# Seven sweeps over a 5120 x 5120 matrix: no block kept, centred weights, sums copied inside a normalisation, later self products

**Profiler page.** The page is one execution under the profiler, slowest core; times in us unless marked ns, Lnnn a source line. Parts: engine busy times, 40 slices in busy tenths (PEclk is TensorE's granted clock), DMA queues, the critical chain, the costliest instruction groups (busy, mean ns, idle before and its releaser), DMA issues.

```text
span 1354.3 us, 15352 instructions
## 1 busy us (share of the span) xinstructions
PE 1318.2 (97%) x6512; PEld 525.6 (39%) x6512; DVE 468.2 (35%) x705; ACT 450.6 (33%) x373; POOL 50.6 (4%) x55
## 2 busy tenths in 40 slices
PE   7999999999999989999999999999998999999996
PEld 4343444433333323444334443344432444443332
DVE  6777677753232222100111100322111523221433
ACT  1121221111434566655466554455563000000000
POOL 0000000010000000000000000000000000000011
PEclk9999999999999989999999999999999999999999
DMA  9999999999999837788578777678867777758996
GB/s 379 421 421 421 421 421 421 421 421 421 421 421 376 294 129 289 282 276 284 196 282 288 271 278 249 215 265 284 294 215 271 269 254 248 265 202 335 420 420 274
DMA packets 65124, 431.17 MB, mean 318 GB/s; under 512 B 12193, under 2 KB 12449, under 8 KB 12961
## 3 DMA queue, kind: packets, MB, share of 16 engines
q1 hardware_dynamic: 59200, 428.63, 82.9%
q10 hardware_dynamic: 5856, 1.56, 0.5%
HBM read 428.86 MB, written 1.31 MB: 318 GB/s over the span
## 4 chain that ended last, share of the span: by engine, by line
PE 88%; DMA 8%; issue 1%; DVE 1%; SPq 1%; ACT 0%; POOL 0%; POOLq 0%; DVEq 0%
PE acc L535 40%; PE acc_next L524 25%; PE acc_next L535 17%; DMA slot<-in_A_transposed 6%; PE transposed L509 2%; PE nat L550 2%; DMA slot<-in_A_natural 2%; SPq L402 1%; PE transposed L573 0%; ACT slot L435 0%; PE transposed L562 0%; POOL row_rstd L458 0%; DVE acc_sb L689 0%; DVE work L594 0%; DVE work L593 0%
## 5 line engine op out<-in xcount | busy, mean ns | idle before, releaser
L535 PE MATMUL acc<-slot,features 128*64 128x512 f32 x2720 | 628.4, 598 | 19.1 <-DMA slot<-in_A_transposed 9.0
L435 ACT ACTIVATE slot<-slot 128x2048 f32<-128x2048 f32 x210 | 395.4, 1906 | 379.6 <-DMA slot<-in_A_transposed 174.5
L524 PE MATMUL acc_next<-slot,features 128*128 128x512 f32 x792 | 346.7, 595 | 0.0
L535 PEld LDWEIGHTS acc<-slot,features 128*64 128x64 f32 x2720 | 190.8, 137 | 376.2 <-issue 333.5
L535 PE MATMUL acc_next<-slot,features 128*64 128x512 f32 x1144 | 267.7, 593 | 1.8 <-DVE partial L709 1.8
L524 PEld LDWEIGHTS acc_next<-slot,features 128*128 128x128 f32 x792 | 148.3, 190 | 184.8 <-issue 178.4
L689 DVE TENSOR_TENSOR acc_sb<-acc,partial 128x512 f32<-128x512 f32 x47 | 32.5, 692 | 452.9 <-issue 207.0
L607 DVE TENSOR_REDUCE rowsums_then_x3T<-slot 128x4 f32<-128x2048 f32 x81 | 180.3, 2280 | 6.9 <-DMA slot<-in_A_natural 6.1
L535 PEld LDWEIGHTS acc_next<-slot,features 128*64 128x64 f32 x1144 | 84.3, 137 | 156.1 <-issue 154.7
L423 ACT ACTIVATE partial<-transposed 128x512 f32<-128x512 f32 x76 | 44.6, 593 | 210.0 <-PE transposed L509 210.0
L691 DVE COPY acc_sb<-acc 128x512 f32<-128x512 f32 x23 | 15.9, 691 | 248.2 <-PE acc L535 205.4
(11 more groups left out here) (54 smaller groups left out, 229.9 us busy)
## 6 DMA issues: line engine op xcount, KB each, us to landing
slot<-in_A_transposed SPq DMA_DIRECT2D x325, 1024.0 KB, 6.8
slot<-in_A_natural SPq DMA_DIRECT2D x81, 1024.0 KB, 26.4
partial<-in_xT SPq DMA_DIRECT2D x2, 640.0 KB, 5.5
out<-features ACTq DMA_DIRECT2D x10, 128.0 KB, 15.4
slot<-in_x SPq DMA_DIRECT2D x1, 1024.0 KB, 8.0
weights_sb<-in_weights SPq DMA_DIRECT2D x2, 128.0 KB, 3.1
slot<-in_x SPq DMA_DIRECT2D x1, 256.0 KB, 8.3
vectors_sb<-in_vecs ACTq DMA_DIRECT2D x1, 160.0 KB, 5.0
```

The lines of the kernel that those rows point to most:

```text
L435: nc.scalar.activation(slot_sb[bufs[dst]["slot"]][:], source[:], ACT.Square).then_inc(squares_done, 1)
L524: last = nc.tensor.matmul(bank[:], feats[:, st["J"] * TC + q, low:low + 2, :].rearrange("p b d -> p (b d)"), a[:, q, :], start=NEXT in fir ...
L535: last = nc.tensor.matmul(bank[half, :], x_op[:, st["J"] * TC + q, :], a[:, q, :], start=part in first and q < 2, stop=ends_here and q >= 2)
```

**Timings so far.**

| what | before |
| --- | --- |
| time, median of 3 (lowest to highest) | 1354.98 us (1354.08 to 1355.98) |
| the profiled execution: its time, its span | 1356.2 us, 1354.3 us |
| PE busy | 1318.2 us, 97% |
| DVE, ACT busy | 468.2 us, 450.6 us |
| DMA moved | 431.17 MB, mean 318 GB/s |
| loads of A: transposed, natural | 325 and 81 blocks of 1 MB |
| mean granted TensorE clock | 0.996 |

**Task.**

```python
x = ln(x + gnn0(x))   # e = x + scaled x @ W_u or W_i;  h = A @ (A.T @ e);  ln(h)*gamma + beta + x
x = ln(x + gnn1(x))   # w = A * A;  three times: y = (w @ y) @ W.T + b
x = ln(x + gnn2(x))   # 1 - 0.1*x - 0.01*sum(x * (A @ x))
x = ln(x + gnn3(x))   # concat(x, (A @ x) / (rowsum(A) + 1)) @ W.T
```

**Change tried.** It does four things. The diagonal blocks are no longer held: each sweep from 2 on loads its own again, and their squares are made in place. The weights of sweeps 4 and 6 (and the bias b2) are centred once at the start, so that the norms of these sweeps leave out the row mean; in sweep 4 residual and bias are added ahead of the product. Where the next step's sums are complete early, their copy (`copy_sums`, the old code of lines 679 to 710 moved into a function) is issued between the variance and the wait for its root. Of the ten products of x3 with W_SELF three stay in sweep 5, and seven stand in sweep 6.

```diff
@@ plan()
-    kept_bufs = {r: early[r, r] for r in EARLY if r in EARLY[r]}
...
-                kept = i == j
-                if kept:
-                    if i not in kept_bufs:
-                        kept_bufs[i] = load(s, i, j)
-                    own = kept_bufs[i]
-                elif s == 1 and (i, j) in early:
+                if s == 1 and (i, j) in early:
                     own = early[i, j]
                 else:
                     own = load(s, i, j)
...
-                    if this_w and (kept or not next_w):
+                    if this_w and not next_w and j in shared:
@@ layers_kernel()
+    gap_steps = {k + 1 for k, ms in project_after.items() if k + 1 < len(steps) and max(needs(steps[k + 1]), needs(steps[k])) < min(ms)}
...
-    self_at = [(project_at[X3_FIRST + c + 2], project_at[X3_FIRST + c + 2] + 2) for c in range(NC - 3)]
-    behind = project_at[X3_FIRST + NC - 2]
-    self_at += [(behind + 4, behind + 6), (behind + 9, behind + 11), (project_at[X3_FIRST + NC], project_at[X3_FIRST + NC + 1])]
+    self_at = [(c, project_at[X3_FIRST + c + 2], project_at[X3_FIRST + c + 2] + 2) for c in range(3)]
+    for n, cs in ((X3_FIRST + NC, (9, 8)), (X3_FIRST + NC + 2, (7, 3)), (X3_FIRST + NC + 4, (6, 5)), (X3_FIRST + NC + 6, (4,))):
+        q = ends[n, THIS][0]
+        self_at += [(c, q + 1 + 4 * e, q + 3 + 4 * e) for e, c in enumerate(cs)]
@@ VectorE
+            def spread(meanwhile=None):
                 link(V.tensor_tensor(h2[:], h1[:], h1[:], ALU.mult))
                 norms[0] += 1
                 link(V.tensor_reduce(s4[:], h2[:], AX.X, ALU.add))
                 V.tensor_scalar(v4[:], s4[:], D * EPS, None, ALU.add).then_inc(var_ready, 1)
+                if meanwhile is not None:
+                    copy_sums(meanwhile)
                 dve.wait_ge(rstd_ready, norms[0])
...
@@ finish(n), sweep 4 and sweep 6
+                if s == 4:
+                    link(V.tensor_tensor(h0[:], feat[RESIDUAL[s]][:, rows, :], vec4(V_B2), ALU.add))
...
-                    link(V.tensor_tensor(h0[:], src, vec4(V_B2), ALU.add))
-                    link(V.tensor_tensor(h0[:], h0[:], feat[RESIDUAL[s]][:, rows, :], ALU.add))
-                    centre(h0[:])
+                    link(V.tensor_tensor(h1[:], src, h0[:], ALU.add))
+                    spread(meanwhile)
...
-                    link(V.tensor_tensor(h0[:], h0[:], dst, ALU.add))
-                    centre(h0[:])
+                    link(V.tensor_tensor(h1[:], h0[:], dst, ALU.add))
+                    spread(meanwhile)
@@ before the steps
+            centred = slice(W_L1_2, W_NEIGH + 1)
+            link(V.tensor_reduce(s4[:, 0:3], w_sb[:, centred, :], AX.X, ALU.add))
+            link(V.scalar_tensor_tensor(w_sb[:, centred, :], s4[:, 0:3].unsqueeze(2).to_broadcast([P, 3, D]), -1.0 / D,
+                                        w_sb[:, centred, :], ALU.mult, ALU.add))
...
-                    finish(m)
+                    finish(m, meanwhile=k + 1 if k + 1 in gap_steps else None)
```

More of the change, by code:

```diff
@@ L253, in layers_kernel @@
         project_after.setdefault(k, []).append(n)
+    gap_steps = {k + 1 for k, ms in project_after.items() if k + 1 < len(steps) and max(needs(steps[k + 1]), needs(steps[k])) < min(ms)}
     project_at = {n: k for k, ns in project_after.items() for n in ns}
-    self_at = [(project_at[X3_FIRST + c + 2], project_at[X3_FIRST + c + 2] + 2) for c in range(NC - 3)]
-    behind = project_at[X3_FIRST + NC - 2]
-    self_at += [(behind + 4, behind + 6), (behind + 9, behind + 11), (project_at[X3_FIRST + NC], project_at[X3_FIRST + NC + 1])]
-    self_turned = {t: c for c, (t, _) in enumerate(self_at)}
-    self_multiplied = {p: c for c, (_, p) in enumerate(self_at)}
+    self_at = [(c, project_at[X3_FIRST + c + 2], project_at[X3_FIRST + c + 2] + 2) for c in range(3)]
+    for n, cs in ((X3_FIRST + NC, (9, 8)), (X3_FIRST + NC + 2, (7, 3)), (X3_FIRST + NC + 4, (6, 5)), (X3_FIRST + NC + 6, (4,))):
+        q = ends[n, THIS][0]
+        self_at += [(c, q + 1 + 4 * e, q + 3 + 4 * e) for e, c in enumerate(cs)]
+    self_turned = {t: (e, c) for e, (c, t, _) in enumerate(self_at)}
+    self_multiplied = {p: (e, c) for e, (c, _, p) in enumerate(self_at)}
     this_end = {ends[n, THIS][1]: n for n in range(n_chunks)}
@@ L554, in _ @@
                 if k in self_turned:
-                    c = self_turned[k]
+                    e, c = self_turned[k]
                     pe.wait_ge(x_ready, X3_FIRST + c + 1)
                     known = max(known, X3_FIRST + c + 1)
-                    if c >= 1:
-                        pe.wait_ge(x3T_copied, c)
+                    if e >= 1:
+                        pe.wait_ge(x3T_copied, e)
                     for q in range(TC):
@@ L565, in _ @@
                 if k in self_multiplied:
[L567 to L570, removed]
+                    e, c = self_multiplied[k]
+                    pe.wait_ge(x3T_copied, e + 1)
+                    if e >= 1:
+                        pe.wait_ge(self_added, e)
                     for q in range(TC):
@@ L588, in _, with centre @@
             V = nc.vector
-            def centre(src):
+            def centre(src, meanwhile=None):
                 link(V.tensor_reduce(s4[:], src, AX.X, ALU.add))
                 link(V.scalar_tensor_tensor(h1[:], bcast4(s4[:]), -1.0 / D, src, ALU.mult, ALU.add))
+                spread(meanwhile)
+            def spread(meanwhile=None):
                 link(V.tensor_tensor(h2[:], h1[:], h1[:], ALU.mult))
@@ L652, in _ @@
[L652 to L669, removed]
@@ L670, in _, with copy_sums @@
[L670 to L678, removed]
+            copied = set()
+            def copy_sums(k):
+                if k in copied:
+                    return
+                copied.add(k)
+                n = steps[k]["n"]
+                s = steps[k]["sweep"]
@@ L710, in _, with sum_rows, finish @@
                     ins.then_inc(partial_saved, 1)
+            def sum_rows(st):
+                b = bufs[st["buf"]]
+                dve.wait_ge(slot_loaded[b["slot"]], 16 * b["loads"])
+                V.tensor_reduce(rowsum[:, st["I"], st["J"] * TC:(st["J"] + 1) * TC], slot_sb[b["slot"]][:], AX.X, ALU.add).then_inc(rowsums_done, 1)
+            def finish(n, meanwhile=None):
+                s = n // NC
+                i = row_chunk(n)
+                rows = slice(i * TC, (i + 1) * TC)
+                src = nat[n % 2][:, 0]
+                dst = feat[OPERAND[s + 1]][:, rows, :]
+                if s == 4:
+                    link(V.tensor_tensor(h0[:], feat[RESIDUAL[s]][:, rows, :], vec4(V_B2), ALU.add))
+                if s == 5:
+                    x2 = feat[RESIDUAL[s]][:, rows, :]
+                    link(V.tensor_scalar(h2[:], x2, 0.9, 1.0, ALU.mult, ALU.add))
+                dve.wait_ge(projected, n + 1)
+                if s == 0:
+                    last = V.tensor_copy(dst, src)
+                elif s == 1:
+                    centre(src)
+                    link(normed(h0[:]))
+                    link(V.tensor_tensor(h0[:], h0[:], vec4(V_GAMMA), ALU.mult))
+                    link(V.tensor_tensor(h0[:], h0[:], vec4(V_BETA), ALU.add))
+                    link(V.scalar_tensor_tensor(h0[:], feat[RESIDUAL[s]][:, rows, :], 2.0, h0[:], ALU.mult, ALU.add))
+                    centre(h0[:])
+                    last = normed(dst)
+                elif s in (2, 3):
+                    last = V.tensor_tensor(dst, src, vec4(V_B0 + s - 2), ALU.add)
+                elif s == 4:
+                    link(V.tensor_tensor(h1[:], src, h0[:], ALU.add))
+                    spread(meanwhile)
+                    last = normed(dst)
+                elif s == 5:
+                    link(V.tensor_tensor(h0[:], src, x2, ALU.mult))
+                    link(V.tensor_reduce(s4[:], h0[:], AX.X, ALU.add))
+                    link(V.scalar_tensor_tensor(h0[:], bcast4(s4[:]), -0.01, h2[:], ALU.mult, ALU.add))
+                    centre(h0[:], meanwhile)
+                    last = normed(dst)
+                else:
+                    link(V.tensor_tensor(h0[:], src, bcast4(rdeg[:, rows]), ALU.mult))
+                    link(V.tensor_tensor(h1[:], h0[:], dst, ALU.add))
+                    spread(meanwhile)
+                    last = normed(dst)
+                last.then_inc(x_ready, 1)
+                dve.wait_ge(x_ready, n + 1)
@@ new lines, in _ @@
+            dve.wait_ge(inputs_loaded, 16 * N_INPUTS)
+            link(V.tensor_tensor(pp_sb[:], par_sb[:, 0:4:2], par_sb[:, 1:4:2], ALU.mult))
+            UT = USERS // P
+            link(V.tensor_scalar(dg_sb[:, 0:UT], dg_sb[:, 0:UT], pp_sb[:, 0:1], None, ALU.mult))
+            link(V.tensor_scalar(dg_sb[:, UT:NT], dg_sb[:, UT:NT], pp_sb[:, 1:2], None, ALU.mult))
+            dve.wait_ge(x_loaded, 32)
+            for g, tiles in enumerate(E_GROUPS):
+                rows = slice(tiles[0], tiles[-1] + 1)
```

(30 more changed lines are left out.)

**Outcome.** The kernel now needs 1.6% less time.

The changed kernel took 1333.65 us (median of 4, 1333.3 to 1333.83), the kernel before beside it 1354.53 us: 20.9 us less, a ratio of 0.9843 (95% interval 0.9829 to 0.9857). The forecast was 1336 us, between 1328 and 1346.

What follows compares the result with a forecast made beforehand. TensorE, busy 1318.2 of 1354.3 us, was taken to bound the kernel, so only idle and lower-clock time could be won. Savings of 14 + 4 + 1 = 19 us gave 1336 us, between 1328 and 1346.

Steps and rivals of the forecast that it cites:

- 4.9 us of wait: Turn from sweep 1 to 2: TensorE's longest wait, with every slot held and DMA at 0 GB/s, goes; 4.9 us.
- 2 us of lower clock: Behind the wait at the turn to sweep 2: time lost at clock 0.50, with the recovery, is won; 2 us.
- 5.4 us of waits for squares: Turn to sweep 5: ten more rotating slots let loads and squares run ahead, so these waits go; 5.4 us.
- The 1.8 us early in sweep 4: TensorE's wait for a saved partial sum, counted among the savings from ten more rotating slots; 1.8 us.
- The price of 52 MB more: Some 50 more loads fall into sweeps 2 to 5, where the DMA was busy about three quarters or half the time.
- The feared 25 us of loads in sweep 6: Strongest opposing case: DMA can't fill 18 slots ahead, ten more blocks come in sweep 6; about 1366 us, slower 0.05.
- The moved products: Some 8 us of TensorE's work moves into sweep 6, where it waits for data, and fills 4.1 us of waits.
- The last norm: At the very end of the kernel: the norm loses two operations of 0.42 us, about 0.9 us.

**Why the prediction was right in its sum, and which step missed.**

**The main cause.** Of the 20.9 us, some 13.5 came from the slots that no longer hold diagonal blocks. With the ten blocks held again, and all else changed, the kernel took 1347.0 us instead of 1333.65, and the whole loss fell on the two turns between sweeps, 8.0 us from sweep 1 to 2 and 5.6 us from sweep 4 to 5. With only five blocks held it took 1333.76 us, and with none held but the diagonal squares in slots of their own 1333.6 us. So eight rotating slots were too few there, and thirteen are enough (between the two nothing was run). At the first turn, in the order of loads and uses of the kernel before, the block of row 9 and column 8 had to take the slot of a block whose last use was the step right ahead of its own first use; every other load of that sweep had a lead of seven steps or more. TensorE stood still for 4.9 us until that load had landed. At the second turn the squares of sweep 4 take slots as well: five blocks of row 0 had to take slots that came free only four steps ahead of their squares, and load, square and matmul of a block ran one behind the other, 8.85 us a round in the kernel with the blocks held. With five blocks held the same blocks have nine steps or more.

**The waits at the turns.** The forecast took off 4.9 us of wait, 2 us of lower clock and 5.4 us of waits for squares, 12.3 us in all; 13.4 us by the medians and 13.7 us by the traces came back with the blocks held, and between the traces of before and after each turn gave about 7.0 us. The first was sized well: behind the wait of 4.9 us, TensorE worked for 4.0 us at a granted clock of 0.50, which loses 2.0 us. The second was too small, 5.4 against 7.0 us, since the matmuls that start afresh after each wait also take longer (about 1.95 us a block against 1.72 us without a stop; six such blocks give an estimate of 1.4 us). The 0.50 is the lower of the clock's two levels, 1.2 of 2.4 GHz; it came while TensorE stood still, and the full clock came back after those 4.0 us of work. The Trainium skill's page "TensorE: Matmul & The Clock Gate" (Part 1: The HAM clock gate) says that the clock is halved unless activity releases it; this case's trace agrees with the half.

**The 1.8 us early in sweep 4: the step that missed.** The forecast put this wait, for a saved partial sum, down to the ten more slots. With the ten blocks held it did not come back. It came back at 0.9 us when the sums were copied after the norm again (1335.17 us, 1.5 us slower in all). The waits of the kernel before say so already: they name VectorE's copy as the releaser, not a load, and the copy stood behind a norm of several operations while the sum was ready. The two parts of the change that act on VectorE removed it, half each: two operations less in the norm let the copy start 0.9 us earlier, and the copy within the norm gave the other 0.9 us. The size was right, the cause was not.

**The price of 52 MB more.** The forecast held that the 50 more loads fall where the DMA had room, and that in sweep 6 ten blocks loaded ahead stand in for ten held. That was right: the kernel with the blocks held ran sweeps 2 to 4, and sweeps 5 and 6, in the same time as the changed one, its projections 13.66 to 13.67 us behind through all of the last two sweeps. The feared 25 us of loads in sweep 6 did not come: after the last projection of sweep 5 the changed kernel and the one with the blocks held both still issue 42 loads of A, 44.4 MB. Late in sweep 6 the DMA moves 420 GB/s in the kernel before and in the changed one; in the 30 us ahead of sweep 6, where it had moved 168 GB/s, it now moves 247 GB/s. The Trainium skill's page "DMA: Bandwidth & Descriptors" (Bandwidth) measures 425 GB/s for a load of 16 MB with one core at work; the 420 to 421 GB/s of the full stretches here agree.

**The moved products.** The forecast took 4 us for work moved to where TensorE waits for data. With the products at their old steps the kernel took 1339.35 us, 5.7 us more. The term was a little small. The traces of the two kernels show 7.9 us won in sweep 5 and 2.5 us given back in sweep 6, where the products take the place of waits for data (4.5 us with the old steps). With sweep 5 ending earlier, the loads of sweep 6 are also done earlier: from 1320 to 1325 us the DMA still moves 420 GB/s with the old steps, and 26 GB/s in the changed kernel.

**The last norm.** The forecast was 0.9 us at the end; 1.0 us came there, and another 0.75 us where norms of sweeps 4 and 6 held up TensorE. With the row mean taken off on VectorE again the kernel took 1335.4 us, 1.75 us more.

The four parts undone one by one lose 22.3 us in sum by the medians (13.35, 5.7, 1.52 and 1.75), against 20.9 us measured together and 22.6 us between the two spans. The kernel before itself spreads over 4.8 us, so the difference says nothing sure on overlap. The forecast had 12.3, 4, 1.8 and 0.9 us for them; three of the four came out larger and one a little smaller, so its sum of 19 us did not come about by large errors that cancel.

**What to carry to other kernels.**

A buffer that holds data to save a load also takes away the depth by which loads run ahead; where the DMA has room on average, look at the turns between stages for a load whose slot comes free only a step or a few ahead of its use, since one such load can cost its whole landing time and a stretch of lower clock. The cost did not grow with each held block: with half of them held it was nothing here, and with all ten 13.4 us. Work that can be done at any time belongs in the stage that waits for data, even if it is the last one.

**What the runs showed of the hardware.**

A stop of 4.9 us on TensorE cost more than its length, and not the same in two traces. The stretch at the lower clock, in the kernel before (first line) and in the kernel with the ten blocks held again (second line; columns: us, busy PE, PEld, DVE, ACT, POOL, PEclk, DMA share, GB/s):

```profile
484.40:491.20 6.80, 4.00 (x10) 1.25 (x12) 0.27 (x1) 0.21 (x1) 0.00 (x0) 0.50 0.29 123
486.50:493.20 6.70, 5.85 (x14) 1.71 (x16) 0.69 (x1) 1.91 (x1) 0.00 (x0) 0.50 0.03 10
```

In both the clock stands at 0.50. In the first, 4.0 us of TensorE's work fall into it, and in the second 5.85 us, as it came later against the end of the stop. Half of that is lost, 2.0 and 2.9 us; with the stop of 4.9 us this gives 6.9 and 7.8 us, against 7.0 and 8.0 us by which TensorE came behind the changed kernel at this turn.

These two kernels also vary most from run to run: 17 runs of the kernel before lie between 1353.88 and 1358.68 us and the four with ten blocks held between 1345.84 and 1350.54 us, while the runs of each other kernel lie within 0.6 us. The longest runs of both have the lowest mean clocks: 0.995 and 0.994 for 1358.68 and 1358.04 us, 0.994 for 1350.54 us, against 0.996 or 0.997 in the rest whose clock is known. That the lower clock falls on more or less work there is likely by the two traces, but no trace of a long run shows it.

Five shorter stops, of 0.2 to 1.5 us and all within 20 us, left the clock at 1.00 at the turn to sweep 5 of the kernel with the blocks held.
